# Three moves in the attention phases: the context's turn, the output projection's bank, the fourth maximum

**Trace summary.** How to read it: one execution, slowest core, us unless ns; L and a number is a source line. 1 busy time by engine, 2 the same in 40 slices (tenths; PEclk the granted TensorE clock), 3 DMA queues, 4 the chain that set the end, 5 groups by cost and what they waited for, 6 DMA issues and landing times. The chain is left out here.

```text
span 3991.9 us, 98866 instructions
## 1 busy us (share of the span) xinstructions
PE 3305.0 (83%) x32004; PEld 2841.8 (71%) x32005; DVE 2522.3 (63%) x5692; ACT 1700.9 (43%) x3522; POOL 1556.5 (39%) x3040
## 2 busy tenths in 40 slices
PE   5989964599899993788885689888888883779999
PEld 4777753499799992667674477777777773779998
DVE  5777759644344443777774577777777776944444
ACT  3565540133333331555553355555555551023333
POOL 3444426165233325667652334343434334201110
PEclk8999985599999996999998799999999996579999
DMA  5666635354222225788763354555444543423332
GB/s 131 167 161 164 166 107 168 89 111 115 68 76 76 76 70 137 183 189 196 190 167 102 94 130 128 131 128 127 129 124 126 131 127 104 133 79 95 94 94 85
DMA packets 711486, 495.69 MB, mean 124 GB/s; under 512 B 85081, under 2 KB 690137, under 8 KB 711145
## 3 DMA queue, kind: packets, MB, share of 16 engines
q1 hardware_dynamic: 674969, 438.57, 41.8%
q0 software_dynamic: 36176, 52.66, 5.3%
HBM read 192.79 MB, written 93.46 MB: 72 GB/s over the span
## 5 line engine op out<-in xcount | busy, mean ns | idle before, releaser
L1567 DVE TENSOR_TENSOR experts_xT_lo<-experts_PX,experts_xT_hi 128x256 fp32r<-128x256 f32 x264 | 112.1, 425 | 479.5 <-ACT experts_xT_hi L1549 479.5
L523 ACT ACTIVATE mha_probs<-mha_ST 128x512 f32<-128x512 f32 x512 | 303.9, 594 | 255.2 <-PE mha_ST L391 253.4
L1544 ACT ACTIVATE experts_hid<-experts_PH 128x512 f32<-128x512 f32 x264 | 157.9, 598 | 560.3 <-PE experts_PH L1504 560.3
L523 ACT ACTIVATE xattn_probs<-xattn_ST 128x512 f32<-128x512 f32 x512 | 302.9, 592 | 185.5 <-PE xattn_ST L391 185.2
L681 DVE TENSOR_REDUCE xattn_nmax<-xattn_S 128x4 f32<-128x512 f32 x512 | 344.4, 679 | 12.4 <-PE xattn_S L379 12.4
L681 DVE TENSOR_REDUCE mha_nmax<-mha_S 128x4 f32<-128x512 f32 x512 | 340.0, 680 | 5.9 <-PE mha_S L379 5.8
L1528 PE MATMUL experts_PY<-experts_wd_hi,experts_hT_hi 128*128 x1056 | 318.9, 302 | 0.1
L1528 PE MATMUL experts_PY<-experts_wd_lo,experts_hT_hi 128*128 x1056 | 297.5, 282 | 0.0
L1528 PE MATMUL experts_PY<-experts_wd_hi,experts_hT_lo 128*128 x1056 | 297.0, 281 | 0.0
L379 PE MATMUL mha_S<-mha_ks,mha_qs 96*128 96x128 bf16 x2048 | 207.5, 225 | 22.6 <-DMA mha_ks<-mha_k_parts 18.1
L1504 PE MATMUL experts_PH<-experts_wu_hi,experts_xT_hi 128*128 x528 | 211.6, 401 | 5.1 <-DVE experts_xT_lo L1567 5.1
(11 more groups left out here) (300 smaller groups left out, 10411.0 us busy)
## 6 DMA issues: line engine op xcount, KB each, us to landing
xattn_qs<-xattn_q_parts SPq DMA_DIRECT2D x384, 128.0 KB, 2.6
xattn_ks<-xattn_k_parts SPq DMA_DIRECT2D x384, 128.0 KB, 2.5
mha_qs<-mha_q_parts SPq DMA_DIRECT2D x384, 128.0 KB, 2.5
mha_ks<-mha_k_parts SPq DMA_DIRECT2D x384, 128.0 KB, 2.5
expert_rows_scratch<-experts_y_out SPq DMA_DIRECT2D x136, 128.0 KB, 1.9
xattn_ctx_in<-in_ctx SPq DMA_DIRECT2D x32, 512.0 KB, 5.3
x_scratch<-xattn_y_out SPq DMA_DIRECT2D x128, 128.0 KB, 2.6
route_x_in<-x_scratch SPq DMA_DIRECT2D x32, 512.0 KB, 4.6
```

Source lines behind the costliest of these rows:

```text
L523: act.activation(probs[:, i % 2, HB * j:HB * j + HB, :].rearrange("p h q -> p (h q)"), ST[j % 2][:, :], ACT.Exp, scale=float(HD) ** -0.5). ...
L1544: act.activation(hid[:, i % 2, :], PH[i % 2][:, :], ACT.Gelu).then_inc(gelu_done, 1)
L1567: dve.tensor_tensor(xT_lo[:, k, :, :].rearrange("p c t -> p (c t)"), PX[k][:, 0:D], xT_hi[:, k, :, :].rearrange("p c t -> p (c t)"), ALU.s ...
```

**Timings so far.**

- time, median of 3 (lowest to highest): 3995.26 us (3986.84 to 3999.74)
- the profiled execution's own time: 3993.69 us
- span of the profiled execution: 3991.9 us
- PE busy, all of the span: 3305.0 us (83%)
- DVE, ACT, POOL busy: 2522.3, 1700.9, 1556.5 us
- 300 to 400 us (xattn0): PE, DVE, ACT busy, granted clock: 90.43, 75.14, 58.56 us, 1.00
- 1700 to 1800 us (xattn1): the same: 82.49, 78.30, 53.79 us, 0.97
- 2600 to 2700 us (mha): the same: 90.08, 79.18, 55.55 us, 0.98
- 2900 to 3000 us (mha): the same: 87.03, 72.91, 51.49 us, 0.93

**Reference program.**

```python
x = x + L0_xattn(ln(x), ctx)    # 16 heads of 16; out = softmax(q k^T / 4) v; out @ Wo + bo
x = x + L0_ffn(ln(x))           # 2 of 8 experts for each token, and one shared
x = x + L1_xattn(ln(x), ctx)    # as the first, windows of 128
x = x + L1_ffn(ln(x))           # n1 = ln(x): two attentions mixed by a router; then 2 of 8 experts
# every attention, for one sequence of 128 tokens:
scores = einsum('qhd,khd->hqk', q, k) / 4
out = einsum('hqk,khd->qhd', softmax(scores), v).reshape(128, 256)
return out @ Wo + bo
```

**Change tried.** PE turns the normalised context (L413) right behind the turned maxima (L442) in the second quarter of every step; before, it did so in the third quarter. For that the turned maxima go to columns of X that the turned context does not use. ACT copies the maxima, then oT_hi, then the weighing's result o_un (L529), all in its second quarter and ahead of the third exponential; before, o_un and oT_hi stood behind the third exponential. The output projection is written to the first half of PO instead of X: the next turn of o_un into X no longer waits for DVE's bias sum (L706), and the weighing does. DVE takes the fourth maximum of a step (L681) ahead of the bias sum instead of behind it and, in mha, the mixing behind it.

```diff
--- before.py
+++ after.py
@@ -178,6 +178,7 @@
         PO = ps("PO", [P, H // HB, P], F32)
         X = ps("X", [P, T], F32)
         R = [ps(f"R{j}", [P, T], F32) for j in range(2)]
+        y_psum = PO[:, 0:KC, :].rearrange("p c t -> p (c t)")
 
         w_loaded = [sem(f"w_loaded{u}") for u in range(U)]
         b_loaded = sem("b_loaded")
@@ -398,6 +399,8 @@
                     wait(pe, o_un_done, ub(1, i))
                     wait(pe, fill_freed, fl(m, 8 + b // 2))
                     wait(pe, exp_done, ub(4, i, 4))
+
+                    wait(pe, y_bias_done, ub(1, i - 1))
                     for h in range(H):
                         j, q = h // HB, h % HB
                         last = pe.matmul(PO[32 * q:32 * q + 32, j, :], v_aug[:, k, b, h, :], probs[:, i % 2, h, :], start=True, stop=True)
@@ -407,8 +410,6 @@
 
                     d = i - 2
                     wait(pe, o_tok_done, ub(1, d + 1))
-                    if ub_valid(i + 1):
-                        wait(pe, mT_done, ub(1, i + 2))
                     for c in range(KC):
                         last = pe.transpose(X[:, c * P:(c + 1) * P], o_tok[:, 8 * c:8 * c + 8, :].rearrange("p h d -> p (h d)"), ident[:, :])
                     last.then_inc(oT_ready, 1)
@@ -421,14 +422,11 @@
                             scores(i + 2, j)
                         if ub_valid(i):
                             scores_turned(i, j)
-                        if j == 2 and ub_valid(d) and r not in (1, 2):
-                            turn_normalised(i)
                         if j == 0 and ub_valid(d):
                             wait(pe, o_un_done, ub(1, d + 1))
 
                             if ub_valid(i):
                                 wait(pe, mT_done, ub(1, i + 1))
-                            wait(pe, y_bias_done, ub(1, d))
                             for q in range(H // HB):
                                 last = pe.transpose(X[:, q * P:(q + 1) * P], o_un[:, q, :], ident[:, :])
                             last.then_inc(o_turned, 1)
@@ -439,9 +437,8 @@
                             wait(pe, mpart_done, ub(4, i + 2))
                             wait(pe, mT_done, ub(1, i + 1))
                             wait_apart(pe, o_tok_done, ub(1, d + 1), pe_passed)
-                            pe.transpose(X[:, 0:P // 2].bitcast(BF16), mparts[:, (i + 1) % 2, :], identb[:, :]).then_inc(mT_ready, 1)
-                        if j == 2 and ub_valid(d) and r in (1, 2):
-
+                            pe.transpose(X[:, D:D + P // 2].bitcast(BF16), mparts[:, (i + 1) % 2, :], identb[:, :]).then_inc(mT_ready, 1)
+                        if j == 1 and ub_valid(d):
                             turn_normalised(i)
                         if r == 0:
                             if j == 0 and v_late:
@@ -455,8 +452,10 @@
                             fill(m, 8)
                         if j == 3 and ub_valid(d):
                             wait(pe, oT_lo_done, ub(1, d + 1))
+
+                            wait(pe, o_un_done, ub(1, min(i, N)))
                             u = (d // G) % U
-                            product(X[:, 0:D], [((oT_hi[:, kc, :], oT_lo[:, kc, :]), (whi[:, u, 3, kc, :], wlo[:, u, 3, kc, :]))
+                            product(y_psum, [((oT_hi[:, kc, :], oT_lo[:, kc, :]), (whi[:, u, 3, kc, :], wlo[:, u, 3, kc, :]))
                                                 for kc in range(KC)]).then_inc(y_ready, 1)
                         if r == 3 and j == 3 and not v_late:
                             fill(m, 9)
@@ -522,19 +521,21 @@
                                 wait(act, pv_done, ub(1, i - 1))
                             act.activation(probs[:, i % 2, HB * j:HB * j + HB, :].rearrange("p h q -> p (h q)"), ST[j % 2][:, :], ACT.Exp,
                                            scale=float(HD) ** -0.5).then_inc(exp_done, 1)
-                        if j == 2 and ub_valid(i - 1):
+                        if j == 1 and ub_valid(i + 1):
+                            wait(act, mT_ready, ub(1, i + 2))
+                            if ub_valid(i - 2):
+
+                                wait(act, oT_ready, ub(1, i - 1))
+                            wait(act, negmax_stacked[(i + 1) % 2], 16 * ((i + 1) // 2))
+                            act.activation(mT[:, (i + 1) % 2, :], X[0:PARTS * H, D:D + P // 2].bitcast(BF16), ACT.Copy).then_inc(mT_done, 1)
+                        if j == 1 and ub_valid(i - 2):
+                            wait(act, oT_ready, ub(1, i - 1))
+                            act.activation(oT_hi[:, :, :].rearrange("p c t -> p (c t)"), X[:, 0:D], ACT.Copy).then_inc(oT_hi_done, 1)
+                        if j == 1 and ub_valid(i - 1):
                             wait(act, pv_done, ub(1, i))
 
                             wait(act, o_turned, ub(1, i - 1))
                             act.activation(o_un[:, :, :].rearrange("p c t -> p (c t)"), PO[:, :, :].rearrange("p c t -> p (c t)"), ACT.Copy).then_inc(o_un_done, 1)
-                        if j == 2 and ub_valid(i - 2):
-                            wait(act, oT_ready, ub(1, i - 1))
-                            act.activation(oT_hi[:, :, :].rearrange("p c t -> p (c t)"), X[:, 0:D], ACT.Copy).then_inc(oT_hi_done, 1)
-                        if j == 1 and ub_valid(i + 1):
-                            wait(act, mT_ready, ub(1, i + 2))
-
-                            wait(act, negmax_stacked[(i + 1) % 2], 16 * ((i + 1) // 2))
-                            act.activation(mT[:, (i + 1) % 2, :], X[0:PARTS * H, 0:P // 2].bitcast(BF16), ACT.Copy).then_inc(mT_done, 1)
                         if r == 0:
 
                             if U == 1 and j < KC:
@@ -685,7 +686,7 @@
                     d = i - 2
                     u, b = (d // G) % U, d % G
                     for j in range(4):
-                        if ub_valid(i + 2) and j < 3:
+                        if ub_valid(i + 2):
                             maximum(i + 2, j)
                         if ub_valid(d):
                             if j == 0:
@@ -703,7 +704,7 @@
                                 wait(dve, y_ready, ub(1, d + 1))
 
                                 wait(dve, y_done, ub(1, d))
-                                dve.tensor_tensor(y_bias[:, :], X[:, 0:D], bo[:, u, :], ALU.add).then_inc(y_bias_done, 1)
+                                dve.tensor_tensor(y_bias[:, :], y_psum, bo[:, u, :], ALU.add).then_inc(y_bias_done, 1)
                             if j == 3 and U == 2:
                                 if u == 0 and b == 0:
 
@@ -721,9 +722,6 @@
                                     wait(dve, y_done, ub(1, d - 3))
                                 out = x_res[:, b, :] if u == 0 else y_out[:, b % 2, :]
                                 dve.scalar_tensor_tensor(out, y_bias[:, :], p_use[:, b, u:u + 1], x_res[:, b, :], ALU.mult, ALU.add).then_inc(y_done, 1)
-                        if ub_valid(i + 2) and j == 3:
-
-                            maximum(i + 2, j)
                         mn, rn = (i + 7 + lead) // G, (i + 7 + lead) % G
                         if mn % U == 0 and ug_valid(mn) and rn == 0 and j == U - 1:
                             normalise(mn, 2)
```

**Estimate beforehand.** TensorE was taken as busiest in the attention phases, stopping at bank X. Savings of 70, 40 and 17 us sum to 127; about a third returns, leaving 85 to 90: 3907 us, range 3860 to 3970.

**Effect.** New time over old: 0.9766, so faster.

The changed kernel takes 3900.19 us (median of four runs, 3890.79 to 3907.47) beside 3992.34 us before (median of four): a ratio of 0.9766, with a 95% interval of 0.9742 to 0.9791, so about 93 us less. The profiled execution took 3904.01 us, its span is 3902.3 us.

The account below looks back on a forecast made before the run.

Parts of the forecast that it names:

- The wait for the context's low part: TensorE's output projection in the attention phases: copying the high part earlier saves 0.58 us at each of 121 stops, 70 us.
- the remainder: Rest of the projection's wait for the low part: stays, since the low part (0.42 us) still follows VectorE's third maximum.
- The wait for the bias sum: TensorE's turn of the next context in X: its 48.1 us wait goes almost wholly with the projection's own bank, 40 us.
- The fourth maximum: On VectorE: no longer waits for the projection, so the maxima's parts come earlier, saving half of TensorE's 34.6 us, 17 us.
- A third given back to VectorE and the gathers: About a third of 127 us returns as waits on VectorE and xattn1's gathers, leaving 85 to 90 us.
- The way to a slower kernel: ScalarE's two copies (0.95 us) delay the third and fourth exponentials in 256 steps: 243 us added, about 4111 us; held unlikely.

**Why the prediction was right, and where its terms were off.**

The main cause of the gain is that the PSUM bank X no longer holds the output projection, so that VectorE's bias sum, which reads the projection, holds up nothing else in X. With that alone put back the changed kernel takes 3968.0 instead of 3900.2 us, 68 of the 93 us, and TensorE waits 125.3 us for the bias sum instead of 0.5 us. But the bank is not 68 us by itself: alone it gave 25 us. The rest is what it allows: VectorE may take the fourth maximum of a step ahead of the bias sum, which with the other two parts in place is worth 31 us; with the projection left in X and the early turn in place, the same order costs 19 us, and these 19 are part of the 68. The turn of the normalised context with ScalarE's new order is the third part, 43 us by itself, which is the most that any part gave alone, and 27 us on top of the others. Added in the order turn, bank, maximum, the three gave 43, 18 and 31 us. The maximum alone was not run.

The forecast of 3907 us, faster by some 2%, was right in way and size, and so was its reading of where TensorE stopped: at the bank X, for the low part of the turned context and for the bias sum, though each of the two came in fewer than half of the 256 steps (121 and 119 stops). Its sum was 127 us in three terms, less a third. That it met the time within 7 us is partly luck: no row gave the third, two of the terms were too large and one was too small. Point by point:

- **The wait for the context's low part, 70 us for copying the high part earlier: too large.** The step that failed multiplied every stop (121 of them) by the 0.58 us of the weighing's copy, which no longer stands ahead (from its start to the next copy's it was 0.48 us). The wait fell by 39 us (132.3 to 93.3), and the turn with ScalarE's order is worth 27 to 43 us. It pays where a step has no fill, that is no projection of the next units, ahead of the output projection: in xattn0 the fourth step of each group of four fell from 7.76 to 6.99 us with that part alone, and the two steps with query and key fills by 0.12 to 0.13 us. In the changed kernel the low part waits for ScalarE hardly at all (14.9 us, where it was 135.3): it now follows VectorE's third maximum, as the forecast had said of the remainder. But many stops had not stood behind ScalarE's copies to begin with. In the steady stretch of each phase, from its first to its last copy of the maxima, the wait fell from 22.9 to 8.4 us in xattn0, but only from 26.8 to 22.8 in xattn1 and from 69.2 to 59.4 in mha. In 14 of mha's stops VectorE had itself just waited over 1 us for a DMA, the load of x for a later group's statistics, and the maximum and the low part came behind that in its program. VectorE's rows at such a stop before the change:

```profile
2504.55 0.75 DVE L583 BATCH_NORM_STATS2 mha_stats<-mha_x_in 128x6 f32<-128x256 f32 x2 [1.37 <-DMA mha_x_in<-x_scratch]
2505.22 0.67 DVE L681 TENSOR_REDUCE mha_nmax<-mha_S 128x4 f32<-128x512 f32 x1
2505.82 0.41 DVE L700 TENSOR_TENSOR mha_oT_lo<-mha_X,mha_oT_hi 128x256 fp32r<-128x256 f32 x1
```

  and TensorE's:

```profile
2506.28 0.39 PE L331 MATMUL mha_X<-mha_whi,mha_oT_hi 128*128 128x256 f32 x1 [2.03 <-DVE mha_oT_lo L700]
```

  These 14 stops took 36.2 us before and 36.2 us after, and VectorE's wait for that load stayed too; its row before and after:

```profile
DVE mha_stats L583 <- DMA mha_x_in<-x_scratch: 42.7, 16, 10.1
DVE mha_stats L584 <- DMA mha_x_in<-x_scratch: 43.5, 16, 9.7
```

  What an earlier load would give was not tried.
- **The wait for the bias sum, 40 us: the mechanism right, the size off both ways.** The wait went from 48.1 to 0.5 us, and the bank gave 25 us alone and 18 on top of the turn. A stop cost more than its row shows. The turn of the unnormalised context starts right behind the turned scores when nothing holds it; TensorE's timeline of mha before the change:

```profile
2517.24 0.39 PE L391 MATMUL mha_ST<-mha_qs,mha_ks 99*128 99x128 bf16 x4
2518.01 0.63 PE L433 MATMUL mha_X<-ident,mha_o_un 128*128 128x128 f32 x4 [0.39 <-DVE mha_y_bias L706]
```

  and after it:

```profile
2460.93 0.39 PE L392 MATMUL mha_ST<-mha_qs,mha_ks 99*128 99x128 bf16 x4
2461.15 0.61 PE L431 MATMUL mha_X<-ident,mha_o_un 128*128 128x128 f32 x4
```

  From start to start it was 0.77 us and is 0.22 us: 0.55 us came free where the row shows 0.39, since the modelled end of the turned scores covers the rest. Against that, what was gained in the steps with fills was partly lost elsewhere: with the bank alone the two fill steps of a group in xattn0 gained 0.46 and 0.57 us, and the step ahead of them lost 0.13 us.
- **The fourth maximum, 17 us by half of the wait for the maxima's parts: right that it gains, wrong why and how much.** That wait did not fall (34.6 to 43.9 us in the xattn phases). The maximum's 31 us come by VectorE's own order: it idled 67.1 + 61.0 us for the projection before the change and 30.3 + 27.3 us after, and with the maximum ahead two of the four steps of a group in xattn0 are shorter by 0.34 and 0.38 us; the two fill steps, where VectorE hardly waits for the projection, stay as they were.
- **A third given back to VectorE and the gathers: the size, 127 against 93, a guess that came out.** Waits did grow: for the normalised context from 8.2 to 30.3 us, which comes with the bank (20.9 us with the bank alone, 7.9 with the turn alone), and for the maxima's DMA from 4.3 to 21.5 us over the three phases, which comes with the turn (21.1 us with the turn alone, 7.4 with it taken back). The code makes the maxima's copy wait for the context's transposes now; that this makes the DMA wait is not shown, since it is 7.7 us with ScalarE's old order, where the copy waits for them too. Most was lost in xattn1, which gained 7.0 us where xattn0, with as many units, gained 33.0. There GpSimd's program holds TensorE once a group; GpSimd's timeline after the change:

```profile
1819.59 0.20 POOL L794 TENSOR_TENSOR xattn_rstd<-xattn_rstd,xattn_square 128x4 f32<-128x4 f32 x1 [0.18 <-POOL xattn_square L793]
...
1821.21 1.00 POOL L814 DMA_INDIRECT xattn_rows_in<-expert_rows_scratch,xattn_place_now  x1 [0.81 <-POOL xattn_place_now L811]
1822.52 0.95 POOL L814 DMA_INDIRECT xattn_rows_in<-expert_rows_scratch,xattn_place_now  x1 [0.30 <-issue]
1823.47 0.21 POOL L832 CAST xattn_mparts<-xattn_nmax 128x16 bf16<-128x16 f32 x1
...
1824.42 0.22 POOL L838 TENSOR_TENSOR xattn_mparts<-xattn_mres,xattn_mparts 128x16 bf16<-128x16 f32 x1
```

  and TensorE's:

```profile
1824.79 0.22 PE L440 MATMUL xattn_X<-identb,xattn_mparts 128*128 128x128 bf16 x1 [2.42 <-POOL xattn_mparts L838]
```

  The normalisation's steps and two gathers of about 1 us each stand ahead of the parts of the maxima, so at such a stop an earlier maximum would not bring them earlier. That GpSimd paces xattn1 is read from these rows and was not tried by a run of its own. The three parts do not add up there as they do elsewhere: in one execution each, the steady stretch of xattn1 took 550.3 us before, 543.3 with all three parts, but 539.3 with the bank and the maximum alone and 537.3 with the turn and the maximum alone. So what the third part adds to either of these pairs, it adds in xattn0 and mha. The granted clock may be part of it: in this stretch it stood at 0.50 for 64.9 us after the change, 30.7 before, 58.0 with the bank and the maximum alone and 34.1 with the turn and the maximum alone, and at 1.00 for the rest.
- **The way to a slower kernel, ScalarE's copies delaying the exponentials: did not happen.** TensorE has no wait for an exponential after the change either. The opposite was the risk: TensorE's early turn without ScalarE's early copies makes 3956.6 us, 56 more than with them, and VectorE then waits 185.4 us for the high part instead of 14.9.

What stays open: why the fourth step of a group in xattn0 shortens less with all three parts (7.12 us) than with the turn alone (6.99 us), why two parts do better than three in xattn1, and what a GpSimd program with the parts ahead of the gathers would give there.

**What to carry to other kernels.**

A PSUM bank that serves several purposes in turn acts like a lock between engines, and its price can be more than the wait that it shows: here it also forbade an order on another engine that was good without it, so free the bank first and then reorder. Measure each part of a change alone and taken back: here parts gave 25 and 43 us alone, 68 and 27 us taken back, and one of them changes its sign without another. Where an in-order engine idles for a result, look for ready work right behind that wait: one such move on VectorE was worth 31 us here, and ScalarE's order of three copies 56 us. Before you price a stop by the instruction that ended it, look at what that instruction's own engine had waited for: 14 of the stops here went back to a DMA and kept all of their 36 us.

**What the runs showed of the hardware.**

A wait that ends within the modelled end of the matmuls ahead leaves no idle time in the profile, and goes into busy time: in xattn0 TensorE's busy time fell by 18.9 us at the same granted clock (0.99) and nearly the same number of matmuls in the stretch (5589 and 5593), beside 14.2 us less idle time, together the 33.0 us that the phase gained. The starts of neighbouring groups tell such a wait, the idle column doesn't.

The granted clock of TensorE did not rise with less waiting: it went from 0.97 to 0.94 in xattn1 and from 0.95 to 0.94 in mha. In mha after the change TensorE stopped 4.01 us for the low part and then 0.80 us for a DMA. From 2440 to 2444 us, ahead of the long stop, the clock was 1.00, the 2.4 GHz level; from 2448 to 2456 us, behind it, it was 0.50, the 1.2 GHz level, and from 2458 us on 1.00 again. A group of four score matmuls took 0.61 and 0.65 us at the lower level, and 0.39 to 0.40 us from 2457.56 us on. Such a fall lies at each of the 14 stops of mha behind VectorE's wait for x after the change. In xattn1 after the change 12 of the 15 falls lie at a stop for GpSimd's parts, and the time at the lower level went from 30.7 to 64.9 us of the stretch; in mha it went from 95.6 to 112.6 us. What the lower clock costs in all was not measured. An estimate from these numbers for xattn1: the 34.2 us more at half speed cost at most 17 us, if TensorE had work in all of them.
